# Moving the first input rows to ScalarE's DMA queue, with the first weight at the head of SyncE's queue, in an eight-core fused transformer kernel

## The chip, the cores and the metric

The kernel runs on the 8 cores of one Trainium2 chip, two dies of four cores. Each core takes 2 of 16 sequences and runs the same program with all weights; the cores exchange nothing. The metric is the device time of the slowest core in microseconds (us).

## The reference

Four layers, each a cross-attention and a feed-forward part, are applied one after another to `x` (16 sequences x 128 tokens x 256 features, float32). Cut to layer 0, where the change begins:

```
sup = relu(ctx @ W_fc.T + b_fc);  ref = relu(layernorm(x) @ W_fc.T + b_fc)
q = ref @ W_q.T;  k = sup @ W_k.T                    # 16 heads of 16
p = softmax(q k^T / 4);  attn = heads(p @ sup) @ W_v.T + b_v
x = ref + attn
# feed-forward of layer 0: scores of 8 experts, the best one picked, low-rank update, gated
...
# layer 1: latent attention (16 heads of 128 + rotary 64, a window mask), then 1f: causal
#          attention and a mixture of 8 experts; layer 2: one-head attention, a binarised
#          linear map; layer 3: attention of 32 heads, a ternary-weight relu^2 feed-forward
```

## The kernel before

**Tiling.** The two sequences of a core are its two streams, `s` = 0 and 1. A stream's activations are one tile of 128 tokens x 256 features. Everything is float32 but one sum over ternary weights; a float32 product of TensorE is two matmul records in the profile, a transpose is one. All weights are loaded whole into SBUF.

**Order.** The work is cut into named steps such as `('0 ref', 0)`: layer 0, step ref, stream 0. Four lists written out by hand (`PE_ORDER`, `DVE_ORDER`, `ACT_ORDER`, `POOL_ORDER`) give the order in which each engine runs its steps; each engine is strictly in order, and semaphores tie the engines together. PSUM is handed out by two rings in the order in which the steps stand in `PE_ORDER`: four banks of 512 columns for most steps, two of 1024 columns for score-like ones (`SCORE_JOBS`, `prep c fc` among them). A step that comes to a slot waits until the step that had it before has been emptied. Moving a step in `PE_ORDER` therefore also moves slots.

**Warming.** `WARM` names steps ahead of which TensorE multiplies ones by ones into the step's own bank (line 1205), some products that nobody reads. `('0 zT', 0): 9` are the first nine, from the kernel's start; `('0 ref', 0): 8` stand between the transposes of stream 0 and its first product with `W_fc`.

**The start.** `x[0]` is loaded (L433, SyncE's queue) and normalised: `0 ask` is statistics on VectorE (L804 to L809), then a power on GpSimd (L495), and `0 z` is the normalised tile (L814). `0 zT` transposes it (PE L1181, copied out by ACT L597), which needs the identity that is loaded by L590 on ScalarE's queue. `0 ref` (PE L1188) multiplies by `W_fc`, which is the transfer `fc` (L435, 259 KB). `0 sup` uses the context rows `cxT` (L437) and the same weight. `0 k`, `0 q`, `0 s` follow.

SyncE issues all loads but one, in this order: x[0], fc, cxT[0], k0, q0, x[1], cxT[1], v0, w0f, rows, w1k, w1, w1q and so on.

**Steps named `prep`.** They transform weights and depend on no activation. `prep c ...` centres a weight: a product with ones on TensorE gives the column means (`mean_of`, L1241), VectorE subtracts them (`centre`, L829). `prep c in` and `prep c q` have an addition on GpSimd first. `prep 2T` transposes a weight of layer 2 (PE L1289). `masks` on GpSimd builds the masks of a stream, on VectorE it is one reduction (L968). `1f gate` (L1122, L1125) multiplies the experts' gate and up products, `1f m` transposes the result.

Of the kernel before, what the change touches and what calls it, by code (L numbers as in the profile page):

```python
# [73 lines left out]
def columns(tile, names):  # L74
# [11 lines left out]


PE_ORDER = [
# [26 lines left out]

DVE_ORDER = [
# [16 lines left out]
    ('store', 1),  # L133
]


ACT_ORDER = [
# [19 lines left out]


POOL_ORDER = [
    ('0 ask', 0), ('0 ask', 1), ('0 z', 1), ('prep sel',), ('0 z', 0), ('0 ref rows', 0), ('0f ask', 0),  # L160
    ('0 ref rows', 1), ('1 ask', 0), ('0f ask', 1), ('ctx mean', 0), ('prep c in',), ('1 ask', 1), ('ctx mean', 1),
# [6 lines left out]
]  # L168
# [26 lines left out]

WARM = {('0 zT', 0): 9, ('0 ref', 0): 8, ('0 k', 0): 3, ('0 v', 1): 1, ('1 zT', 0): 2, ('0f mod', 1): 1,
        ('1 qc', 1): 1, ('1f kq', 1): 1, ('2 s', 1, 0): 1, ('3 s', 0, 0): 2, ('3 s', 1, 0): 2, ('3f zT', 1): 1}


# [27 lines left out]
def program(nc, A):  # L229
    score, general = Ring(jobs(True), 2), Ring(jobs(False), 4)  # L230

    with ExitStack() as ctx:
# [20 lines left out]
        rows = sb("rows", width(ROW_NAMES))  # L253
# [176 lines left out]

        @block.sync
        def _(sp):
            sp.dma_start(x_in[0][:, :], A["x"][0]).then_inc(x_loaded[0], 16)  # L433
            for name, at in (("fc", AT_FC), ("k0", AT_K), ("q0", AT_Q)):
                sp.dma_start(w0[:, at], A["w0"][:, at]).then_inc(loaded[name], 16)  # L435
                if name == "fc":
                    sp.dma_start(cxT[0][:, :], A["ctxT"][0]).then_inc(cxT_loaded[0], 16)  # L437
            sp.dma_start(x_in[1][:, :], A["x"][1]).then_inc(x_loaded[1], 16)
            sp.dma_start(cxT[1][:, :], A["ctxT"][1]).then_inc(cxT_loaded[1], 16)
            sp.dma_start(w0[:, AT_V], A["w0"][:, AT_V]).then_inc(loaded["v0"], 16)  # L440
            sp.dma_start(w0f[:, :], A["w0f"]).then_inc(loaded["w0f"], 16)
            sp.dma_start(rows[:, 0:EARLY_ROWS], A["rows"][0:EARLY_ROWS].partition_broadcast(P)).then_inc(loaded["rows"], 16)
            for name, tile in (("w1k", w1k), ("w1", w1), ("w1q", w1q)):
                sp.dma_start(tile[:, :], A[name]).then_inc(loaded[name], 16)
            sp.dma_start(const[:, FIRST:], A["const"][:, FIRST:]).then_inc(loaded["const"], 16)
            sp.dma_start(heads(w_query[0:QC, :], H1)[:, :, KVC:P], heads(A["qr"], H1)).then_inc(loaded["qr"], 16)
            for name, tile in (("w2f", w2f_rows), ("w1o", w1o), ("w3f", w3f), ("w1f", w1f)):
                sp.dma_start(tile[:, :], A[name]).then_inc(loaded[name], 16)
            sp.dma_start(causal[:, :], A["causal"]).then_inc(loaded["causal"], 16)
            sp.dma_start(seg_i[:, :], A["seg"]).then_inc(masks_loaded, 16)  # L450
            sp.dma_start(keep_i[:, :], A["keep"].partition_broadcast(P)).then_inc(masks_loaded, 16)
            sp.dma_start(pad_i[:, :], A["pad"].partition_broadcast(P)).then_inc(masks_loaded, 16)
            for name, tile in (("w3", w3), ("wm", wm)):
                sp.dma_start(tile[:, :], A[name]).then_inc(loaded[name], 16)
            for s in range(STREAMS):
                sp.dma_start(cx[s][:, 0:WIDTH], A["ctx"][s]).then_inc(cx_loaded[s], 16)
            sp.dma_start(rows[:, EARLY_ROWS:], A["rows"][EARLY_ROWS:].partition_broadcast(P)).then_inc(loaded["late_rows"], 16)
            for name, *of in DVE_ORDER:
                if name == "store":
                    s, = of  # L460

                    moved(sp, "3f out", s)
                    sp.dma_start(A["out"][s], x[s][:, :]).then_inc(x_stored, 16)
            sp.wait_ge(x_stored, 16 * STREAMS)
# [122 lines left out]
        @block.scalar  # L587
        def _(act):
            S = nc.scalar
            act.dma_start(const[:, 0:FIRST], A["const"][:, 0:FIRST]).then_inc(loaded["first"], 16)  # L590
            act.wait_ge(ones_ready, 1)
            S.activation(table_use[:, :], ones[:, 0:1], ACT.Copy)
# [1188 lines left out]
```

## Time and profile before

| | us |
|---|---|
| three runs | 185.79, 186.02, 205.9 |
| median | 186.02 |
| the profiled execution's own time | 186.04 |
| its span, from the first to the last instruction, on the slowest core (core 3) | 184.3 |
| spans of the other cores | 181.3 to 182.7 |
| PE, DVE, ACT, POOL busy on core 3 | 169.1, 121.2, 91.6, 65.8 |

The profiled execution's time exceeds its longest span by 1.8 us, and it stands at the median of the runs. A single run at 205.9 is a disturbed one. TensorE is busy for 92% of the span; times inside the kernel are counted from the first instruction of the core.

### The profile page before, as it was taken

Reading aid. Unit: us, or ns where it says so; the run is one execution under the profiler, and the core shown is the slowest. Engines: PE = TensorE matmul, PEld = TensorE weight load, DVE = VectorE, ACT = ScalarE, POOL = GpSimd, SP = SyncE. Lnnn points to the kernel's source line nnn. Section 1 sums busy time; section 2 is a strip of 40 time slices with the busy share of each in tenths; the row PEclk is TensorE's granted clock in tenths of the full one; section 3 lists DMA queues with packets and bytes.
Section 4 is the critical chain, followed back from the end, with each engine's and each line's share of the span. In section 5 each row is a group of like instructions: output and inputs, shape, how many; then the busy total and the mean of one; then the engine's idle time right before and its main releaser. Section 6 shows DMA issues by size and latency. Waiting matters only on the chain.

```text
span 184.3 us, 3836 instructions; the slowest of 8 cores (181.3 to 184.3 us)
## 1 busy us (share of the span) xinstructions
PE 169.1 (92%) x1290; PEld 128.6 (70%) x1290; DVE 121.2 (66%) x546; ACT 91.6 (50%) x233; POOL 65.8 (36%) x101
## 2 busy tenths in 40 slices
PE   7899899999789999999988789899998989998994
PEld 7798789867355879685766565355876757695892
DVE  1116739898998899972393839859636697773631
ACT  3024669838417399967237362233316163774320
POOL 4115200015029848090081750200003499881200
PEclk9999999999999999999999999999999999999999
DMA  5999999859940000000000000000000000000001
GB/s 70 262 212 324 257 324 305 298 197 332 316 172 3 5 2 0 4 0 0 0 0 4 4 0 4 0 0 0 0 0 4 2 0 4 0 2 4 0 4 57
DMA packets 5891, 14.59 MB, mean 79 GB/s; under 512 B 2288, under 2 KB 4080, under 8 KB 5360
## 3 DMA queue, kind: packets, MB, share of 16 engines
q1 hardware_dynamic: 5728, 14.28, 26.5%
q8 instruction: 11, 0.18, 0.4%
q10 hardware_dynamic: 144, 0.07, 0.1%
q14 instruction: 8, 0.07, 0.1%
HBM read 14.08 MB, written 0.26 MB: 78 GB/s over the span
## 4 chain that ended last, share of the span: by engine, by line
PE 51%; DVE 30%; POOL 9%; issue 4%; ACT 3%; DMA 2%; DVEq 0%; ACTq 0%; POOLq 0%
PE general_psum L1181 10%; DVE prob_rows L857 6%; POOL prob_rows L565 6%; PE general_psum L1188 5%; PE score_psum L1196 4%; PE general_psum L1617 4%; PE general_psum L1471 3%; PE general_psum L1196 3%; PE general_psum L1205 3%; PE score_psum L1645 2%; PE score_psum L1412 2%; PE general_psum L1658 2%; POOL prob_rows L573 2%; PE score_psum L1532 2%; PE general_psum L1551 2%
## 5 line engine op out<-in xcount | busy, mean ns | idle before, releaser
L495 POOL TENSOR_TENSOR rstd<-var_eps,minus_half 128x1 f32<-128x1 f32 (+1 forms) x18 | 10.3, 576 | 74.9 <-DVE var_eps L809 74.9
L1181 PE MATMUL general_psum<-const,prob_rows 128*128 128x128 f32 x194 | 26.7, 276 | 1.8 <-POOL prob_rows L565 1.6
L565 POOL TENSOR_TENSOR prob_rows<-prob_rows,peak 128x512 f32<-128x512 f32 x24 | 24.3, 1042 | 7.1 <-DVE peak L857 7.1
L1181 PEld LDWEIGHTS general_psum<-const,prob_rows 128*128 128x128 f32 x194 | 21.5, 141 | 6.6 <-POOL prob_rows L565 4.8
L690 ACT ACTIVATE probs<-general_psum 128x512 f32<-128x512 f32 x28 | 15.5, 598 | 5.1 <-PE general_psum L1181 4.7
L857 DVE CUSTOM_DVE_ANT_0 prob_rows<-score_psum,mask 128x128 f32<-128x128 f32 x64 | 13.8, 286 | 2.8 <-PE score_psum L1412 2.6
L597 ACT ACTIVATE zT<-general_psum 128x256 f32<-128x256 f32 x16 | 6.1, 384 | 16.7 <-PE general_psum L1181 16.6
L1196 PE MATMUL score_psum<-wm,zT 128*128 128x512 f32 x32 | 14.3, 595 | 0.0
L1205 PE MATMUL general_psum<-ones 128*128 128x128 f32 x54 | 11.4, 374 | 1.9 <-POOL ones L480 1.0
L1205 PEld LDWEIGHTS general_psum<-ones 128*128 128x128 f32 x54 | 10.3, 280 | 2.6 <-DVE big L963 1.1
L597 ACT ACTIVATE big<-general_psum 128x512 f32<-128x512 f32 x16 | 9.1, 597 | 5.8 <-PE general_psum L1181 5.5
L674 ACT ACTIVATE prob_rows<-prob_rows,peak 128x128 f32<-128x128 f32 x34 | 10.6, 393 | 2.5 <-DVE peak L857 2.4
L857 DVE DVE_READ_ACCUMULATOR2_ANT peak<- 128x1 f32 x130 | 10.8, 83 | 0.0
L573 POOL TENSOR_TENSOR prob_rows<-prob_rows,inverse 128x512 f32<-128x512 f32 x8 | 8.1, 1040 | 7.4 <-DVE inverse L981 7.4
L1196 PEld LDWEIGHTS score_psum<-wm,zT 128*128 128x128 f32 x32 | 5.9, 190 | 6.3 <-issue 6.2
L857 DVE CUSTOM_DVE_ANT_0 prob_rows<-score_psum,causal 128x128 f32<-128x128 f32 x32 | 7.0, 286 | 3.2 <-PE score_psum L1230 3.1
L1384 PEld LDWEIGHTS score_psum<-kcT,big 128*128 128x128 f32 x64 | 7.6, 192 | 0.9 <-issue 0.9
L688 ACT ACTIVATE probs<-general_psum 128x512 f32<-128x512 f32 (+1 forms) x14 | 7.1, 551 | 2.3 <-PE general_psum L1181 2.2
L1532 PE MATMUL score_psum<-w_query,qcT 96*128 96x512 f32 x16 | 7.7, 604 | 0.4 <-DVE qcT L1083 0.4
L1384 PE MATMUL score_psum<-kcT,big 128*128 128x128 f32 x64 | 7.9, 276 | 0.0
L1551 PE MATMUL general_psum<-w_out,big 128*128 128x256 f32 x32 | 7.6, 386 | 0.0
L1617 PE MATMUL general_psum<-wm,big 128*128 128x256 f32 x32 | 7.6, 379 | 0.0
(271 smaller groups left out, 375.5 us busy)
## 6 DMA issues: line engine op xcount, KB each, us to landing
wm<-in_wm SPq DMA_DIRECT2D x1, 3072.0 KB, 31.0
w1o<-in_w1o SPq DMA_DIRECT2D x1, 2560.0 KB, 14.0
w1q<-in_w1q SPq DMA_DIRECT2D x1, 1280.0 KB, 12.1
w3f<-in_w3f SPq DMA_DIRECT2D x1, 1280.0 KB, 18.4
w<-in_w SPq DMA_DIRECT2D x3, 256.0 KB, 7.2
w<-in_w SPq DMA_DIRECT2D x1, 768.0 KB, 22.4
w1f<-in_w1f SPq DMA_DIRECT2D x1, 714.0 KB, 17.5
w_query<-in_qr SPq DMA_DIRECT2D x1, 384.0 KB, 15.1
```

The source lines that it names most:

```text
L565: G.tensor_tensor(part, part, spread(top[:, a * 4:a * 4 + 4], P), ALU.subtract).then_inc(rows_lowered[s], 1)
L573: G.tensor_tensor(part, part, spread(inverse[s][:, own], P), ALU.mult).then_inc(rows_divided[s], 1)
L597: S.activation(out, source(bank), ACT.Copy).then_inc(emptied(*job), 1)
L690: S.activation(probs_of(s, layer, g, a)[:, 0:n], bank[:, 0:n], ACT.Exp, scale=-1.0).then_inc(emptied(*job), 1)
L857: ins = V.tensor_tensor_reduce(out=out[:, own], in0=bank[:, own], in1=mask[:, :], scale=scale, scalar=worst, op0=ALU.add, op1=ALU.min, acc ...
L1181: ins = T.transpose(bank[:, b * P:b * P + P], source[:, b * P:b * P + P], ident)
L1196: ins = T.matmul(out, actT[:, b * P:b * P + P], w[:, b * cols + at:b * cols + at + wide], start=(b == 0), stop=(b == n - 1))
L1205: T.matmul(bank[:, 0:P], ones[:, :], ones[:, :], start=True, stop=True)
L1384: ins = T.matmul(bank[:, i * P:(i + 1) * P], big[s][:, h * P:h * P + P], kcT[s][:, :], start=True, stop=True)
L1532: ins = T.matmul(bank[:, q * 512:(q + 1) * 512], qcT[s][0:QC, :], w_query[0:QC, at:at + 512], start=True, stop=True)
L1551: ins = T.matmul(bank[:, 0:WIDTH], big[s][:, at:at + P], w_out[:, pair * WIDTH:(pair + 1) * WIDTH], start=(pair == 0), stop=(pair == H1 // ...
L1617: ins = T.matmul(bank[:, 0:WIDTH], big[s][:, 1024 + e * INNER:1024 + (e + 1) * INNER], WM["down"][:, e * WIDTH:(e + 1) * WIDTH], start=(e ...
```

## The change

SyncE no longer issues the load of x[0]. ScalarE issues it, ahead of its load of the identity. So the first weight is the first transfer of SyncE's queue and the context rows the second. Two entries of `WARM` are changed, and the four order lists are permuted; no instruction is added or removed beyond the number of warming products, 17 before `0 ref` in the old and 16 in the new.

```
 @block.sync
-            sp.dma_start(x_in[0][:, :], A["x"][0]).then_inc(x_loaded[0], 16)
             for name, at in (("fc", AT_FC), ("k0", AT_K), ("q0", AT_Q)):
 @block.scalar
+            act.dma_start(x_in[0][:, :], A["x"][0]).then_inc(x_loaded[0], 16)
             act.dma_start(const[:, 0:FIRST], A["const"][:, 0:FIRST]).then_inc(loaded["first"], 16)

-WARM = {('0 zT', 0): 9, ('0 ref', 0): 8, ('0 k', 0): 3, ...
+WARM = {('0 zT', 0): 11, ('0 ref', 0): 5, ('0 k', 0): 3, ...
```

The moves in the orders, in words (the first of each pair is the old place):

```
PE:   ('0 ref rows', 0) before ('0 zT', 1)              -> after it
      ('0f zT', 0), ('prep sel',)                        -> swapped
      ('prep c dq',) after ('0f onehot', 0)              -> before ('0 ao', 1, 0)
      ('prep 2T',) after ('1 t', 0, 1)                   -> before ('prep sums',)
      ('prep sums',) before ('1 q', 0, 1)                -> after it
      ('1 qT', 0, 0) after ('1 r', 1)                    -> before ('1 qc', 1)
      ('prep c in',) before ('1 s', 0, 1)                -> before ('1 q', 1, 0)
      ('prep c fc',) after ('1f ao', 0, 0)               -> before ('1 av', 0, 0)
      ('prep c q',) before ('1f out', 1)                 -> after ('1f h', 1)
DVE:  ('prep c sel',), ('prep c dq',)                    -> one and two steps earlier
      ('ctx mean', 0), ('1 ask', 1)                      -> swapped
      ('prep c in',) before ('1 s', 0, 1)                -> before ('1 q', 1, 0)
      ('masks', 0) in 1f route                           -> after ('1 s', 0, 0)
      ('prep c fc',) after ('1f ao', 1, 0)               -> after ('1f z', 0)
      ('1f ao', 1, 0) after ('1f route', 0, 0)           -> before it
      ('1f router', 1) after ('1f gate', 0, 1)           -> before it
      ('prep c q',) after ('1f res', 1)                  -> before ('1f gate', 1, 0)
      ('3f z', 0), ('3f h', 0)                           -> ahead of ('3f z', 1)
ACT:  ('prep 2T',) after ('1 t', 0, 1)                   -> after ('1 q', 0, 1)
      ('1 q', 0, 1) after ('0f onehot', 1)               -> before ('0f y', 1)
      ('prep query',), ('prep sel',), ('1 qT', 0, 0), ('1f res', 1), ('0 zT', 1) by one or two steps
POOL: ('0 z', 0) to the front of ('prep sel',), ('0 z', 1) behind ('0 ref rows', 0)
      ('ctx mean', 0) before ('0f ask', 1);  ('ctx mean', 1) behind ('masks', 0)
      ('prep c in',) behind ('1 ask', 1);  ('prep c q',) behind ('1f h ask', 1);  ('3 z', 0) before ('3 ask', 1)
```

## Rows read from the trace of the kernel before

**Rows 1.** Spans of four of the eight cores, with the granted TensorE clock.

```profile
core 0: 182.3 us, clock 1.000
...
core 3: 184.3 us, clock 1.000
...
core 6: 181.3 us, clock 1.000
core 7: 182.7 us, clock 1.000
```

**Rows 2.** Chain that ended last, core 3, 0 to 26 us: start, length, what.

```profile
0.73 3.25 DMA x_in<-in_x
...
5.58 0.42 DVE z L814
...
6.04 0.69 PE general_psum L1181 x2
6.73 3.42 PE general_psum L1205 x16
10.15 2.01 PE general_psum L1188 x16
```

**Rows 3.** Timeline of PE, core 3: start, length, what, count, idle time before.

```profile
1.01 4.21 PE L1205 MATMUL general_psum<-ones 128*128 128x128 f32 x18 [1.01 <-POOL ones L480]
...
9.94 1.31 PE L1188 MATMUL general_psum<-zT,w 128*128 128x128 f32 x8
```

**Rows 4.** Timeline of PE, core 6.

```profile
5.43 1.95 PE L1205 MATMUL general_psum<-ones 128*128 128x128 f32 x16
7.22 1.06 PE L1188 MATMUL general_psum<-zT,w 128*128 128x128 f32 x8
```

**Rows 5.** Timeline of PE on core 7, then on core 0: the first product with W_fc.

```profile
8.59 1.13 PE L1188 MATMUL general_psum<-zT,w 128*128 128x128 f32 x8 [0.31 <-DMA w<-in_w]
...
8.16 1.13 PE L1188 MATMUL general_psum<-zT,w 128*128 128x128 f32 x8 [0.51 <-DMA w<-in_w]
```

**Rows 6.** Weight loads of the second warming, core 3 then core 6: busy, mean ns.

```profile
L1205 PEld LDWEIGHTS general_psum<-ones 128*128 128x128 f32 x16 | 3.5, 334 | 0.0
...
L1205 PEld LDWEIGHTS general_psum<-ones 128*128 128x128 f32 x16 | 1.9, 192 | 0.0
```

**Rows 7.** Timelines of SyncE's and ScalarE's queues, core 3: issue and its length.

```profile
0.73 0.38 SPq L433 DMA_DIRECT2D x_in<-in_x  x1
1.17 0.42 SPq L435 DMA_DIRECT2D w<-in_w  x1
1.63 0.43 SPq L437 DMA_DIRECT2D cxT<-in_ctxT  x1
...
0.72 0.40 ACTq L590 DMA_DIRECT2D const<-in_const  x1
```

**Rows 8.** DMA issues, fc on core 3 then on core 6: size, us to landing.

```profile
w<-in_w SPq DMA_DIRECT2D x1, 259.0 KB, 7.1
...
w<-in_w SPq DMA_DIRECT2D x1, 259.0 KB, 3.7
```

**Rows 9.** Chain that ended last, core 3, 100 to 135 us.

```profile
111.43 0.48 DVE valid L968 x2
...
112.54 1.40 DVE w3f L829
```

**Rows 10.** Timeline of PE, core 3, 112 to 121 us.

```profile
113.56 0.60 PE L1241 MATMUL general_psum<-w,ones 128*128 128x256 f32 x2
114.19 1.13 PE L1196 MATMUL general_psum<-w1f,tA 128*128 128x256 f32 x4
...
119.58 0.66 PE L1181 MATMUL general_psum<-const,big 128*128 128x128 f32 x4 [0.60 <-DVE big L1125]
```

**Rows 11.** Chain that ended last, core 3, 56 to 80 us.

```profile
65.81 0.60 DVE w1f L829
```

**Rows 12.** Timeline of DVE, core 3, the gap after `1f z` of stream 0.

```profile
86.86 0.42 DVE L1068 TENSOR_TENSOR big<-score_psum,rope_f 128x256 f32<-128x256 f32 x1 [3.51 <-ACT values L731]
```

More of the change, by code:

```diff
@@ L88 @@
 PE_ORDER = [
[2 rows of a table removed]
[2 rows of a table added]
     ('0 s', 1), ('0 av', 0, 0), ('1 kv', 0), ('prep c sel',), ('0 ao', 0, 0), ('0 t', 1, 0), ('prep query',),
[10 rows of a table removed]
[3 rows of a table added]
+    ('prep sums',), ('0f onehot', 1), ('ctx mean', 0), ('0f mod', 1), ('prep out', 0), ('1 zT', 1), ('1 qT', 0, 0),
[6 rows of a table added]
     ('1f t', 1, 0), ('1f out', 0), ('1f t', 1, 1), ('1f h', 0), ('1f av', 1, 0), ('1f router', 0), ('1f ao', 1, 0),
[1 row of a table removed]
[1 row of a table added]
     ('1f router', 1), ('1f gu', 1, 0), ('1f gu', 1, 1), ('1f m', 0, 1), ('1f moe', 0, 0), ('1f m', 1, 0),
@@ L159 @@
 POOL_ORDER = [
-    ('0 ask', 0), ('0 ask', 1), ('0 z', 1), ('prep sel',), ('0 z', 0), ('0 ref rows', 0), ('0f ask', 0),
-    ('0 ref rows', 1), ('1 ask', 0), ('0f ask', 1), ('ctx mean', 0), ('prep c in',), ('1 ask', 1), ('ctx mean', 1),
[4 rows of a table removed]
+    ('0 ask', 0), ('0 ask', 1), ('0 z', 0), ('prep sel',), ('0 ref rows', 0), ('0 z', 1), ('0f ask', 0),
+    ('0 ref rows', 1), ('1 ask', 0), ('ctx mean', 0), ('0f ask', 1), ('1 ask', 1), ('prep c in',), ('masks', 0),
[4 rows of a table added]
     ('3 s', 0, 3), ('3 s', 1, 0), ('3 s', 1, 1), ('3 s', 1, 2), ('3 s', 1, 3), ('3 z', 1), ('3f ask', 1),
@@ L194, in jobs @@
     return out
-WARM = {('0 zT', 0): 9, ('0 ref', 0): 8, ('0 k', 0): 3, ('0 v', 1): 1, ('1 zT', 0): 2, ('0f mod', 1): 1,
+WARM = {('0 zT', 0): 11, ('0 ref', 0): 5, ('0 k', 0): 3, ('0 v', 1): 1, ('1 zT', 0): 2, ('0f mod', 1): 1,
         ('1 qc', 1): 1, ('1f kq', 1): 1, ('2 s', 1, 0): 1, ('3 s', 0, 0): 2, ('3 s', 1, 0): 2, ('3f zT', 1): 1}
```

73 rows, old and new, of tables (ACT_ORDER, DVE_ORDER, PE_ORDER, POOL_ORDER) are left out of this document.

## The prediction, made before the changed kernel ran

> **What bounds the kernel now.** I read the spans of all cores first. They differ by 3 us, and the slowest, core 3, sets the time [rows 1]. Then I asked each core's timeline of TensorE when the first product that uses a weight begins, `0 ref` of stream 0. It begins at 9.94 us on core 3, 7.22 on core 6, 8.59 on core 7 and 8.16 on core 0 [rows 3 to 5]. Subtracting from the spans gives what comes after it: 184.3 - 9.94 = 174.4, 181.3 - 7.22 = 174.1, 182.7 - 8.59 = 174.1, 182.3 - 8.16 = 174.1. So the whole kernel behind `0 ref` is a fixed length of 174.1 us, whether it starts at 7.2 or at 8.6, and core 3 adds 0.3 for its first slow products. Two things follow. No later transfer binds, for then an early start would be given back. And a microsecond won ahead of `0 ref`, on the core where it begins last, is a microsecond of the kernel's time.
>
> What holds `0 ref` back differs by core. On core 3 the chain runs x[0] landing, statistics, z at 5.58, two transposes at 6.04, and then 16 warming records from 6.73 to 10.15 [rows 2]. The weight had landed long before: issued at 1.17, landed 7.1 us later, at 8.3 [rows 7, 8]. The warming itself is the bound there, because it ran at half speed: 16 records in 3.42 us, 0.214 each, with weight loads of 334 ns, where core 6 needs 1.79 us (5.43 to 7.22), 0.112 each, with loads of 192 ns [rows 2, 4, 6]. The granted clock in the spans' view reads 1.000 for both [rows 1], but the pace of the records shows the level of 1.2 GHz on core 3 and of 2.4 on core 6. What TensorE did before: on core 3 it stood still from 5.22, the end of the first 18 records, to 6.04 [rows 2, 3]. On cores 0 and 7 the clock was up in time, and `0 ref` waited for the weight [rows 5]. On core 6, where fc took only 3.7 us [rows 8], neither waited.
>
> **The change, part by part.** The sum is made on the profiled execution: 186.04 is 1.8 above the longest span and stands at the median of the runs.
>
> *The queues.* SyncE issues x[0] at 0.73 and fc at 1.17 [rows 7]. Without x[0], fc and everything behind it goes out 0.44 earlier. ScalarE's queue is free at 0.72; x[0] goes out there at the same moment as before, and the identity 0.4 later, at about 1.12. It is wanted by the transposes at 6.04, so it has over 1.5 us to spare even if it takes as long to land as x[0] took, 3.25. ScalarE's table load comes 0.4 later, with its first real work behind the transposes: nothing. Where the weight is the bound, `0 ref` then begins at 8.59 - 0.44 = 8.15 on core 7 and 7.72 on core 0. Bounds for fc: no earlier at all (8.59), or as fast as on core 6 (0.73 + 3.7 = 4.4, out of the way altogether).
>
> That x[0] and fc are now in flight together is something this trace does not show; before, fc stood behind x[0] in one queue. Lower bound for x[0]: no delay. Upper bound: it moves back as far as fc used to land behind it. On core 6 fc landed at 4.87, and if x[0] takes fc's place it is late by about 1.7 us; on a core like 3 fc landed at 8.3, which is the far end. I take no delay as likeliest, since x[0] is 128 KB and goes out first by the same 0.01 us, but keep a share for half the 1.7.
>
> The Trainium skill speaks against much gain here: "DMA: Bandwidth & Descriptors", section "Issuing engines are not separate DMA queues", says that transfers started by different engines run on the same 16 DMA engines and interleave, so that a second issuer saves only the time of issuing. By that rule the gain of the queues is the 0.44 of one issue, which is the term that I use from the rows, and its other half, the interleaving, is the rival of the late x[0] below. The section "Queues, rings and completion order" of the same page adds that an engine takes turns between the queues packet by packet.
>
> *The warming.* The first group grows from 18 to 22 records. At core 3's pace, 4.21 / 18 = 0.234 each [rows 3], it ends at 1.01 + 5.15 = 6.16. That is 0.12 past 6.04, when z was ready there, so the standstill of 0.8 us is filled and the price is 0.12. On cores whose z is ready at 5.2 the clock is already up for the last ones, and the price is of the same size; those cores do not set the time. The second group shrinks from 16 to 10 records. With the clock up by then (0.112 each) `0 ref` could begin at 6.16 + 0.69 + 1.1 - 0.2 = 7.8; with the clock still low, at 6.16 + 0.69 + 10 x 0.214 - 0.2 = 8.8 (0.2 is the overlap by which 9.94 in the timeline lies ahead of 10.15 in the chain). So the worst core by TensorE lies between 7.8 and 8.8, and by the weight at 8.15. I take 8.15: 1.8 earlier than 9.94, and the 0.3 of slow first products goes as well.
>
> *The orders.* Behind `0 ref` I walked each move through the timelines of core 3. Two matter.
> (a) `prep c in` on VectorE, 0.60 us, leaves a stretch in which VectorE runs without a break and is the chain [rows 11]; half of the masks' reduction, 0.24 of 0.48 [rows 9], comes in. Its new place is after `prep 3`, where VectorE afterwards waited about 0.4 for ScalarE: -0.36.
> (b) In layer 1f `prep c fc` (1.40) and one reduction of the masks (0.24) leave the chain on VectorE [rows 9], and `prep c q` leaves both VectorE's chain and TensorE at 113.56. What is late next is TensorE: `1f out` of stream 1 still waits for the copy that `prep c q` covered, and begins at about 114.1 instead of 114.19; the two big gate products follow, and then `1f h` and, newly, `prep c q` of 0.45 to 0.6. `1f m` goes from 119.58 to about 119.3, since only 0.60 of idle time stood there [rows 10]. Of over 2 us taken off VectorE 0.3 remains. `prep c fc` costs nothing where it goes: VectorE has a gap of 3.51 us there [rows 12], and on TensorE its 0.5 us takes the place of `prep 2T` of equal length, which goes to an idle 0.9.
> The other moves I cost at nothing. They fill waits of TensorE for ScalarE, or they change who is first of two steps neither of which is late; if their cover is gone each costs its own 0.3 to 0.7 us. The tight ones are `ctx mean` of stream 1, now behind `masks` of stream 0 on GpSimd and due just when TensorE comes to it, and the two banks that the moved steps hold longer. For the orders together I take -0.6, with bounds of -1.2 (everything I found idle is used) and +0.8.
>
> Sum: 8.15 + 174.1 - 0.6 + 1.8 = 183.5.
>
> **The rivals.**
> *A, as forecast:* 183.5, own range 182.7 to 184.4 (`0 ref` 7.8 to 8.6, orders -0.9 to 0). For it: the fixed remainder, and the idle 0.82 on the one core that kept the low clock.
> *B, x[0] comes late by about 0.9 and the standstill stays.* z is ready at 6.9, TensorE has stood still for 0.8 from 6.16, the clock stays low: 6.93 + 0.69 + 2.14 - 0.2 = 9.55, and 9.55 + 173.5 + 1.8 = 184.9. For it: both transfers want the same engines at once.
> *C, the orders cost.* The start gains, but a step in the new place is waited for: +0.6 in place of -0.6 makes 184.7.
> *D, more is won.* The weight lands early on all cores once it is first in its queue, and `0 ref` begins at 7.3, about where core 6 stands: 7.3 + 173.5 + 1.8 = 182.6, or 182.0 with the lower bound of the orders.
> *E, slower than before.* x[0] is caught among fc's packets as fc itself was on core 3. `0 ref` is x[0]'s landing + 2.06 (to the transposes) + 0.69 + 2.14 - 0.2, i.e. + 4.7; from a landing at 5.25 in place of 3.98 on, the start is later than 9.94. If x[0] lands 1.7 later, `0 ref` begins at 10.4, worth 185.7 with the orders' gain and 186.3 without; if it lands with fc at 8.3, 13.0 and 188.3. Against it: on every core x[0] landed by 4.0, before fc's long wait was over.
>
> **How the numbers follow.** A 0.52, B 0.19, C 0.12, D 0.12, E 0.05. The forecast is A's, 183.5. The range takes in B, C and most of D: 182.3 to 185.5. Two per cent is 3.7 us, about what a measurement of this kernel can tell from no change, so faster means below 182.3: only the lower part of D, 0.06. Slower, above 189.7, would need E's far end and orders that cost: 0.02. Same: 0.92.
>
> **What would show it.** In the changed kernel's profile: fc issued at 0.73 and x[0] at 0.72; x[0] landing by 4.0 on all cores (if later, B or E); no idle time of TensorE between the first warming and the transposes; second-group weight loads of 192 ns on every core, and the last `0 ref` of the eight cores at about 8.15. Span minus that start tells of the orders alone: 173.5 if right, 174.1 if they do nothing, more if C. I would be wrong above all if the clock stayed low on some core in spite of the filled gap, or if the transfers of fc took longer than their 0.44 head start.

## The result, and the profile after

The changed kernel takes 190.0 us (median of 4 runs, 189.83 to 191.27), the kernel before beside it 186.07. The ratio is 1.027, interval 1.021 to 1.033: slower, where 183.5 and no measurable change were forecast. (A run of the kernel before at 205.9 us was in a slower state of the chip, which shows now and then in any kernel; such runs are in no comparison.)

Spans and mean granted clocks of the changed kernel, four of the eight cores, against [rows 1]:

```profile
core 0: 189.5 us, clock 0.973
core 1: 183.6 us, clock 0.991
core 2: 182.6 us, clock 1.000
...
core 7: 187.3 us, clock 0.982
```

The cores are 7 us apart now, and seven of them have a mean clock below one, which none had before. The profiled execution is the longest of the four, 191.27, again 1.8 above its longest span. The timeline of TensorE on its slowest core, core 0, and then on core 2 (start, length, what, idle time before it):

```profile
1.01 4.75 PE L1205 MATMUL general_psum<-ones 128*128 128x128 f32 x22 [1.01 <-POOL ones L479]
9.64 0.69 PE L1181 MATMUL general_psum<-const,z 128*128 128x128 f32 x2 [3.87 <-DVE z L814]
10.12 2.34 PE L1205 MATMUL general_psum<-ones 128*128 128x128 f32 x10
12.25 1.91 PE L1188 MATMUL general_psum<-zT,w 128*128 128x128 f32 x8
13.96 1.82 PE L1188 MATMUL general_psum<-cxT,w 128*128 128x128 f32 x8
```

```profile
7.95 0.44 PE L1181 MATMUL general_psum<-const,z 128*128 128x128 f32 x2 [1.88 <-DVE z L814]
8.23 1.28 PE L1205 MATMUL general_psum<-ones 128*128 128x128 f32 x10
9.35 1.06 PE L1188 MATMUL general_psum<-zT,w 128*128 128x128 f32 x8
10.24 1.06 PE L1188 MATMUL general_psum<-cxT,w 128*128 128x128 f32 x8
```

The longer first warming ends at 5.8 and 6.1, close to the 6.16 worked out, but the transposes come at 9.64 and 7.95 instead of 6.04 [rows 2]. TensorE stands still for 3.87 and 1.88 us, where the forecast had nothing. On core 0 the next records run at half the pace of those on core 2: 10 of warming in 2.34 us against 1.28, and the first two sets of products in 1.91 and 1.82 against 1.06 each. The chain of core 0 names the cause, against [rows 2]:

```profile
0.72 6.85 DMA x_in<-in_x
...
9.17 0.42 DVE z L814
...
9.64 0.69 PE general_psum L1181 x2
10.33 2.13 PE general_psum L1205 x10
12.46 3.33 PE general_psum L1188 x16
```

x[0] took 6.85 us from issue to landing where it had taken 3.25. The queues issue as the change says (timelines of ScalarE's and SyncE's queue, core 0; against [rows 7]):

```profile
0.72 0.40 ACTq L589 DMA_DIRECT2D x_in<-in_x  x1
1.16 0.46 ACTq L590 DMA_DIRECT2D const<-in_const  x1
...
0.73 0.39 SPq L434 DMA_DIRECT2D w<-in_w  x1
1.17 0.42 SPq L436 DMA_DIRECT2D cxT<-in_ctxT  x1
```

And this is what the three transfers need from issue to landing, first on core 0, then on core 2, against [rows 8] (DMA issues: size, us to landing):

```profile
w<-in_w SPq DMA_DIRECT2D x1, 259.0 KB, 6.7
x_in<-in_x ACTq DMA_DIRECT2D x1, 128.0 KB, 6.9
...
const<-in_const ACTq DMA_DIRECT2D x1, 66.0 KB, 7.2
```

```profile
w<-in_w SPq DMA_DIRECT2D x1, 259.0 KB, 5.0
x_in<-in_x ACTq DMA_DIRECT2D x1, 128.0 KB, 5.2
...
const<-in_const ACTq DMA_DIRECT2D x1, 66.0 KB, 5.5
```

On seven cores x[0] now lands 0.2 us behind fc, on core 5 0.6: at 5.4 to 7.6, where it had landed at 3.1 to 4.0. The identity, issued 0.4 later, lands at 6.0 to 8.3, before at 3.3 to 4.2. fc itself lands at 5.2 to 7.4; before, on the four cores where it was quick, at 4.7 to 5.2, and on the others at 8.0 to 8.5. So `0 ref` begins at 8.83 to 12.25 instead of 7.22 to 9.94.

The granted clock in stretches of core 0 (us; busy times of PE, PEld, DVE, ACT and POOL with counts; granted clock; DMA share; GB/s):

```profile
6.00:9.00 3.00, 0.00 (x0) 0.00 (x0) 0.76 (x3) 0.00 (x0) 0.42 (x1) 0.95 1.01 351
9.00:12.00 3.00, 2.36 (x11) 2.36 (x12) 1.17 (x4) 0.38 (x1) 0.69 (x2) 0.50 0.88 221
12.00:16.00 4.00, 4.00 (x23) 4.00 (x22) 0.00 (x0) 0.12 (x1) 2.03 (x7) 0.56 0.99 333
...
104.00:108.00 4.00, 2.09 (x22) 1.50 (x23) 2.79 (x23) 0.51 (x1) 1.81 (x2) 0.96 0.01 2
108.00:112.00 4.00, 4.00 (x21) 3.64 (x20) 1.69 (x14) 1.60 (x4) 2.27 (x3) 0.61 0.01 2
```

There are two low stretches, at the level of 1.2 GHz. The first begins within the standstill of 3.87 us (the clock from 6 to 9 is 0.95) and covers `0 ref`. The second was a surprise. In layer 1f TensorE now waits longer in one place. This is its row on core 0 of the changed kernel, and then the longest wait thereabouts on core 0 before:

```profile
107.64 0.66 PE L1181 MATMUL general_psum<-const,big 128*128 128x128 f32 x2 [1.91 <-DVE big L879]
```

```profile
101.11 0.70 PE L1241 MATMUL score_psum<-signs,ones_signs 128*128 128x512 bf16 x4 [1.37 <-DVE peak L857]
```

Before, `prep c fc` stood there and cut the wait to 1.37. In the new order it runs earlier, TensorE stands still for 1.91 us on every core, and on cores 0, 1, 5 and 7 the clock falls behind it.

Core 0 has one more standstill that no other core of this execution has. It comes between two warming records in layer 0f, and ends with "issue", which means that the profile shows nothing that TensorE waited for. The clock stays up behind it.

```profile
45.55 0.27 PE L1205 MATMUL general_psum<-ones 128*128 128x128 f32 x1 [1.14 <-issue]
```

### The profile page after: what moved, and what is told of

Read it like the earlier page. It is cut to its first block, busy times and chain, and to the rows that moved or that the text cites. A ratio compares the mean times of both kernels' runs of the same rounds, so it can differ in the third digit from the quotient of the medians.

```text
span 189.5 us, 3831 instructions; the slowest of 8 cores (182.6 to 189.5 us)
## 1 busy us (share of the span) xinstructions
PE 170.7 (90%) x1287; PEld 130.9 (69%) x1288; DVE 120.6 (64%) x546; ACT 91.7 (48%) x233; POOL 66.4 (35%) x101
## 4 chain that ended last, share of the span: by engine, by line
PE 61%; DVE 18%; POOL 7%; ACT 7%; DMA 4%; issue 3%; ACTq 0%; DVEq 0%; POOLq 0%
PE general_psum L1181 12%; PE score_psum L1196 8%; PE general_psum L1188 6%; PE general_psum L1196 4%; POOL prob_rows L564 4%; DVE prob_rows L857 4%; PE score_psum L1532 4%; PE general_psum L1617 4%; DMA x_in<-in_x 4%; PE general_psum L1471 4%; ACT prob_rows L674 2%; PE score_psum L1645 2%; PE score_psum L1412 2%; PE general_psum L1658 2%; POOL prob_rows L572 2%
## 5 line engine op out<-in xcount | busy, mean ns | idle before, releaser
L1181 PE MATMUL general_psum<-const,prob_rows 128*128 128x128 f32 x194 | 27.6, 282 | 1.9 <-POOL prob_rows L564 1.2
L1181 PEld LDWEIGHTS general_psum<-const,prob_rows 128*128 128x128 f32 x194 | 22.4, 145 | 6.6 <-POOL prob_rows L564 3.8
L1205 PE MATMUL general_psum<-ones 128*128 128x128 f32 x52 | 10.8, 364 | 3.0 <-issue 1.1
L1205 PEld LDWEIGHTS general_psum<-ones 128*128 128x128 f32 x52 | 9.8, 274 | 2.2 <-DVE big L963 1.1
```

The lines of the kernel that those rows point to most:

```text
L1181: ins = T.transpose(bank[:, b * P:b * P + P], source[:, b * P:b * P + P], ident)
L1205: T.matmul(bank[:, 0:P], ones[:, :], ones[:, :], start=True, stop=True)
```

## The experiments

Times are medians of the runs that are compared; each ratio is to the kernel before on the same chip, with its 95% interval. "Remainder" is a core's span less its start of `0 ref`: 174.0 to 174.3 before.

**The parts by themselves.** The queue move alone in the kernel before:

```
-            sp.dma_start(x_in[0][:, :], A["x"][0])...   # head of SyncE's queue
+            act.dma_start(x_in[0][:, :], A["x"][0])...  # head of ScalarE's queue
```

> The old kernel with the queue move alone: x[0] on ScalarE's queue ahead of the identity, fc at the head of SyncE's, old warming (9 and 8) and old orders. Theory Q (the loss is the late landing of x[0] beside fc): x[0] lands at 5.4 to 7.6 us instead of 3.1 to 4.0, TensorE stands still for 2 to 4.5 us before the transposes, the clock falls on several cores, and the time is 189 to 191 us. Theory O (the orders carry the loss): about 186, at most 187.

189.7 us, ratio 1.030 (1.028 to 1.033). It rests on two runs, 189.51 and 189.85; two more, at 192.46 (the profiled one) and 193.66, are not in it. x[0] lands at 5.8 to 7.5, `0 ref` begins at 11.1 to 13.4. This one line costs as much as the whole change; whether it costs more than the changed kernel's 1.027 the intervals don't tell. The rows show a later start than the changed kernel's 8.83 to 12.25, for the long second warming (16 records) is still behind the late transposes. Core 5, TensorE:

```profile
9.52 0.69 PE L1181 MATMUL general_psum<-const,z 128*128 128x128 f32 x2 [4.29 <-DVE z L814]
9.99 3.62 PE L1205 MATMUL general_psum<-ones 128*128 128x128 f32 x16
```

The standstill in layer 0f is here too, 1.80 us on core 0 and 1.05 on core 5, and on both the clock falls behind it, at 46.4 and 46.3. In all the profiles only these two cores and core 0 of the changed kernel stand still there for 1 us or more; why, no run shows.

The rest of the change, with x[0] back at the head of SyncE's queue:

> The changed kernel with x[0] put back at the head of SyncE's queue; new orders and new warming (11 and 5) stay. Theory Q: x[0] lands by 4.0 us, first product of 0 ref at 7.0 to 8.8 us, 184 to 185.5 us. Theory O: the clock still falls at about 100 us on some cores, which costs 1.7 us where it does, and the time stays at 186 or above.

184.34 us, ratio 1.001 (0.998 to 1.004). x[0] lands by 3.5, `0 ref` begins at 7.35 to 8.41. The remainder is 173.3 on cores 0, 5 and 7, and 174.3 to 174.9 on the other five, where the clock falls at about 102.

The new orders alone (old queues, old `WARM`):

> The old kernel with the new orders alone; old queues, old warming. Theory Q: the remainder behind 0 ref is 173.3 us on every core in place of 174.1, 185.3 us. Theory O: the remainder is 174.8 to 175 on cores where the clock falls at about 100 us, because TensorE's standstill there has grown from 1.37 to 1.91 us; 186 to 187.

184.75 us, ratio 1.004 (1.003 to 1.005). Remainder 173.45 on cores 1 and 4, 174.4 to 174.9 on the six cores whose clock falls. The new warming alone (`('0 zT', 0)` 9 to 11, `('0 ref', 0)` 8 to 5):

> The old kernel with the new warming alone (11 and 5). The forecast's step: no standstill before the transposes, the clock up at 0 ref on every core, the worst start of 0 ref set by fc at 8.3 to 8.6 us. Equal to the kernel before on this chip within 0.3% if none of its cores kept the low clock (as its 184.2 us in the last comparison suggests), 1% faster if one did.

184.45 us, ratio 0.998 (0.995 to 1.000). The transposes come at 5.4 to 6.2, `0 ref` at 6.78 to 8.43, and on the worst core it waits for fc. On five cores the second group's weight loads take 192 ns, on cores 2, 4 and 7 still 242, 260 and 232 on average; `0 ref` runs at full pace on all eight, and the clock falls nowhere. The spread of the runs shows what the warming is good for: ten of 35 runs of the kernel before on this chip took 185.05 to 186.30, and none of the eleven compared here more than 184.78.

**The second low stretch.** To ask whether the wait of 1.91 us is its cause, I filled it: the orders and warming of the change, the old queues, and 14 warming records in the wait.

```
-WARM = {('0 zT', 0): 11, ('0 ref', 0): 5, ('0 k', 0): 3, ...
+WARM = {('0 zT', 0): 11, ('0 ref', 0): 5, ('1f o', 0): 7, ('0 k', 0): 3, ...
```

> Old queues, new orders, new warming (11 and 5), and seven more warming products ahead of 1f o of stream 0, where the new orders left TensorE standing for 1.91 us. Theory G (the fall of the clock at about 100 us comes from that standstill): the clock stays up on all cores, the remainder behind 0 ref is 173.2 to 173.4 us on all, and the time is 0.4 to 0.7% below the kernel before. If the fall is from something else: as without the seven, equal to the kernel before.

183.84 us, ratio 0.994 (0.991 to 0.997): faster than both kernels. Core 2 of the orders alone, TensorE's row and two stretches:

```profile
100.97 0.44 PE L1181 MATMUL general_psum<-const,big 128*128 128x128 f32 x2 [1.91 <-DVE big L879]
```

```profile
100.00:104.00 4.00, 3.03 (x15) 2.57 (x16) 2.56 (x22) 1.51 (x3) 3.60 (x4) 0.76 0.01 2
104.00:108.00 4.00, 3.85 (x50) 3.39 (x49) 1.17 (x5) 2.78 (x8) 1.29 (x2) 0.82 0.00 0
```

The same core with the wait filled:

```profile
99.53 1.73 PE L1205 MATMUL general_psum<-ones 128*128 128x128 f32 x14
101.61 0.44 PE L1181 MATMUL general_psum<-const,big 128*128 128x128 f32 x2 [0.35 <-DVE big L879]
```

```profile
100.00:104.00 4.00, 3.65 (x30) 3.21 (x28) 3.38 (x29) 1.47 (x3) 3.56 (x4) 1.00 0.01 4
104.00:108.00 4.00, 3.50 (x50) 2.75 (x48) 1.06 (x6) 2.90 (x8) 1.74 (x3) 1.00 0.00 0
```

The clock stays up on all eight cores, and all eight remainders are 173.2 to 173.4. The other way to the same end is to put `prep c fc` back into its old places on TensorE and VectorE, with the old queues and old `WARM`:

```
-    ('1 s', 1, 1), ('1 t', 0, 1), ('prep c fc',), ('1 av', 0, 0), ...
+    ('1 s', 1, 1), ('1 t', 0, 1), ('1 av', 0, 0), ...
-    ... ('1f s', 1), ('1f ao', 0, 0), ('1f o', 0),
+    ... ('1f s', 1), ('1f ao', 0, 0), ('prep c fc',), ('1f o', 0),
```

> Old queues, old warming, new orders, but prep c fc back at its old places on TensorE and VectorE. Theory G: the clock stays up on all cores with a standstill of 1.4 us; the remainder is 173.3 to 173.7 us and the time 0.2 to 0.5% below the kernel before. If prep c fc does not matter: the clock falls on most cores again and the time is 0.4% above, as with all new orders.

184.45 us, ratio 0.998 (0.995 to 1.002), against 1.004 for the same orders without this edit; the intervals don't overlap. The wait is 1.37 to 1.59 again, the clock is up everywhere, and the remainders are 173.5 to 173.7. So `prep c fc`'s move brings about 0.1 us of the 0.65 that the orders save behind `0 ref` (173.45 where the clock stays up with the orders alone, 173.5 to 173.7 here, 174.1 before), and its price is a fall of the clock worth 1.0 to 1.6.

**What makes x[0] late.** First, x[0] ahead in time: the queue move, with the 1 KB of `seg` at the head of SyncE's queue, so that fc goes out at 1.17 again.

```
+            sp.dma_start(seg_i[:, :], A["seg"])...   # ahead of fc
```

> As the first, but SyncE issues the 1 KB load of seg ahead of fc, so that fc goes out at about 1.17 us as in the old kernel while x[0] goes out at 0.72 on ScalarE's queue. If the head start in time is what let x[0] land early, it lands by 4.3 us and the time is about 186. If it is being in another queue than fc, x[0] lands at 5 to 7.5 us again and the time is 188 to 191.

189.35 us, ratio 1.028 (1.026 to 1.031). x[0] lands at 3.0 to 3.7 on all cores, and next to nothing is won against the queue move alone (1.030), for now the identity is caught. Core 6 of this run, landings and the timeline of TensorE:

```profile
x_in<-in_x ACTq DMA_DIRECT2D x1, 128.0 KB, 2.3
...
const<-in_const ACTq DMA_DIRECT2D x1, 66.0 KB, 7.2
```

```profile
8.50 0.41 PE L1181 MATMUL general_psum<-const,z 128*128 128x128 f32 x2 [3.28 <-DMA const<-in_const]
```

The identity is behind x[0] in its queue and beside fc, and lands at 5.4 to 8.9. Next, each of the small transfers at the head of a queue of its own, fc behind one of them (x[0] and identity exchanged in the kernel before, everything else as it was):

```
-            sp.dma_start(x_in[0][:, :], A["x"][0])...
+            sp.dma_start(const[:, 0:FIRST], ...)...
-            act.dma_start(const[:, 0:FIRST], ...)...
+            act.dma_start(x_in[0][:, :], A["x"][0])...
```

> Old orders and warming; x[0] alone on ScalarE's queue at 0.72 us, the identity at the head of SyncE's at 0.73, fc behind it at 1.17. If the place in time ahead of fc is what counts and not the queue: x[0] and the identity land by 3.0 to 4.2 us on all cores and the time equals the kernel before. If x[0] in another queue than fc is late in itself: x[0] at 5 us or later and 188 or more.

186.02 us, ratio 1.004 (1.000 to 1.007). x[0] on ScalarE's queue lands at 3.3 to 3.8 on seven cores, so the queue that carries it isn't the matter. Core 0:

```profile
x_in<-in_x ACTq DMA_DIRECT2D x1, 128.0 KB, 2.9
```

On core 6 it lands at 5.1, `0 ref` begins at 9.88, and the profiled span of 185.0 is that core's. Eight of the twelve runs took 186.00 us or more, and two of the 35 of the kernel before, so the exchange may cost a little.

The last four runs stand on the changed kernel with the wait in layer 1f filled. That kernel by itself:

> The changed kernel with its queues as they are, and 14 warming records ahead of `1f o` of stream 0, so that TensorE doesn't stand still for 1.91 us at about 100 us. Theory (two separate losses: a late x[0] and identity at the start, and a clock that falls at about 102 us): x[0] still lands at 5.4 to 7.6, TensorE still stands still for 1.4 to 3.9 ahead of the transposes, `0 ref` still begins at 11.5 to 13.3 on the worst core; the clock shows no fall at about 102, and the remainder behind `0 ref` is 173.3 to 174 where it was 175.5 to 177. Ratio to before 1.017 to 1.024, about 1.5 us less than the changed kernel's 1.027. Rival (the fall at 102 is only another sign of the late start): ratio as for the changed kernel, 1.025 to 1.03, and clock falls at about 102 remain.

188.6 us, ratio 1.021 (1.014 to 1.029). The clock doesn't fall at 100 us on any core; x[0] lands at 5.6 to 7.7, TensorE stands still for 1.9 to 3.7, and `0 ref` begins at 9.41 to 12.34. Against 1.027 the ratio alone can't tell the two apart, but the rows do: the start costs what it did, and the later loss is gone (remainders 173.4 to 174.9, where 177.2 was the worst).

On it, fc in two pieces:

```
-            for name, at in (("fc", AT_FC), ...
-                sp.dma_start(w0[:, at], A["w0"][:, at]).then_inc(loaded[name], 16)
+            for half in (slice(0, 3 * KB + WIDTH), slice(3 * KB + WIDTH, 3 * KB + KB * WIDTH)):
+                sp.dma_start(w0[:, half], A["w0"][:, half]).then_inc(loaded["fc"], 16)
```

> As e9 (changed kernel, standstill at 100 us filled), with fc in two transfers of 131 and 128 KB, issued at 0.73 and 1.17; everything behind them on SyncE's queue goes out 0.4 later. Theory (the engines take packets of the two queues in turn; x[0] is 128 packets of 1024 bytes and fc 128 of 2072, 8 of each on an engine, so they end together; now x[0] takes turns with 128 packets of 1048 bytes, and 128 KB less pass before its last one): x[0] lands 0.5 to 0.8 sooner than in e9 on the same footing, 4.9 to 6.9, about 0.1 after the first half of fc; the second half lands 0.6 to 1.0 later, beside or ahead of the identity; `0 ref` on the worst core 0.5 sooner; ratio 1.014 to 1.020 against e9's 1.021. Rival (the time is lost in starting the queues together, not in shared turns): x[0] lands as in e9, 5.6 to 7.7, ratio 1.020 to 1.025.

186.24 us, ratio 1.011 (1.003 to 1.018). And the identity ahead of x[0] on ScalarE's queue:

```
-            act.dma_start(x_in[0][:, :], A["x"][0])...
             act.dma_start(const[:, 0:FIRST], ...)...
+            act.dma_start(x_in[0][:, :], A["x"][0])...
```

> As e9, with the two transfers on ScalarE's queue exchanged: identity (66 KB, 128 packets of 528 bytes) issued at 0.72, x[0] at 1.16 behind it, fc at 0.73 at the head of SyncE's queue. Theory (turns by packets, not by bytes): the small identity takes as many turns as fc and lands only within 0.3 of fc's landing, at 5 to 7, instead of 3.3 to 4.2; x[0] begins behind it, shares with the transfer after fc, and lands 0.5 to 1.3 later than in e9, 6.3 to 8.8; ratio 1.024 to 1.032. Rival (the engines share by bytes, or the small one is served first): the identity lands by 4.5, x[0] takes what fc has left, lands by 7.7, and the ratio is that of e9, 1.021, or less.

189.30 us, ratio 1.024 (1.018 to 1.031), which the interval doesn't tell from 1.021; the landings do. Core 0 with fc in halves, and then core 3 with the identity first:

```profile
w<-in_w SPq DMA_DIRECT2D x1, 131.0 KB, 3.2
x_in<-in_x ACTq DMA_DIRECT2D x1, 128.0 KB, 3.4
w<-in_w SPq DMA_DIRECT2D x1, 128.0 KB, 4.1
```

```profile
w<-in_w SPq DMA_DIRECT2D x1, 259.0 KB, 6.3
x_in<-in_x ACTq DMA_DIRECT2D x1, 128.0 KB, 6.8
const<-in_const ACTq DMA_DIRECT2D x1, 66.0 KB, 6.6
```

The identity is a quarter of fc in bytes, is issued with it, and still lands 0.2 us behind it on all eight cores (5.4 to 7.3). What they have in common is the number of packets. The packet records of the trace show 128 for each of the three transfers, of 2072 bytes for fc, 1024 for x[0] and 528 for the identity. In the changed kernel on core 0 the packets of fc and x[0] lie between each other: half of fc's have begun at 3.66, half of x[0]'s at 4.04. With halves of 128 packets each, x[0] ends 0.2 to 0.3 behind the first half on five cores and lands there at 3.8 to 4.1. On the other three it lands at 5.3 to 5.9, 0.4 to 1.3 behind it. The identity now takes turns with the second half and ends 0.2 to 0.4 behind it, at 5.4 to 7.7; on the four cores where that is before 6 the span is 180.8 to 181.2, on the others 184.0 to 184.3. The identity, and x[0] with whole fc, rule out turns by bytes; the halves alone would not, for they are as large as x[0]. The rival that had the time lost in starting two queues at once would have left x[0] where it was on the five cores too. A third one, that x[0]'s data arrive early and only its completion is told late, fails on the packets of the changed kernel: the last of x[0] ends at 7.08 on core 0 and 5.33 on core 2, 0.5 and 0.6 before the landings. So turns by packets are what these runs leave as the cause.

The last one gives fc a later place than both small transfers, by putting `seg` (1 KB) and `keep` (32 KB) ahead of it:

```
+            sp.dma_start(seg_i[:, :], A["seg"])...
+            sp.dma_start(keep_i[:, :], A["keep"].partition_broadcast(P))...
```

> As e9, with two small transfers that nothing needs early (1 KB and 32 KB) at the head of SyncE's queue, so that fc is issued at about 1.6, after x[0] (0.72) and after the identity (1.16). Theory (what counts is who is issued ahead of fc, not which queue carries it): x[0] lands by 3.7 and the identity by 4.3 on nearly all cores, transposes at 5.9 to 6.3, fc lands at 5.3 to 9.0, `0 ref` at 7.6 to 9.1 on the worst core, no clock fall at the start; ratio 0.994 to 1.003. Rival (x[0] and the identity on one queue, beside a busy SyncE queue, are slow whatever is issued first): identity lands at 7 to 9, `0 ref` at 11 to 13, ratio 1.015 to 1.025.

187.36 us, ratio 1.014 (1.007 to 1.021). x[0] lands at 3.0 to 3.7, but the identity, issued 0.48 ahead of fc, still at 5.0 to 8.7, so my theory for it fell. The time of issuing alone doesn't decide. It may be its place behind x[0] in the queue: on five cores the identity's first packet begins at 2.5 to 3.0, when x[0]'s last ones end, and on cores 0, 2 and 5 only at 4.8 to 5.6. No run tests that by itself. Something else shows here. On core 0 the transfers nearly stop (stretches as above, GB/s last):

```profile
3.00:4.00 1.00, 1.00 (x7) 1.00 (x7) 0.45 (x2) 0.15 (x1) 0.00 (x0) 1.00 0.04 10
4.00:5.00 1.00, 1.00 (x7) 1.00 (x7) 0.32 (x2) 0.00 (x0) 0.50 (x1) 1.00 0.03 8
```

The identity, `keep` and fc were all issued by then, and the first packet of the identity began at 5.45. Why the engines moved 8 to 10 GB/s for two microseconds no run here settles.

## Why the prediction was wrong

The step that failed is in the term of the queues: "I take no delay as likeliest, since x[0] is 128 KB and goes out first by the same 0.01 us". x[0] was delayed on every core, by 1.8 to 4.2 us, and the identity, to 6.0 and later, where I had given it "over 1.5 us to spare". The bounds held the truth, "it moves back as far as fc used to land behind it". Rival E described what came, x[0] "caught among fc's packets", with `0 ref` at x[0]'s landing + 4.7: core 0 shows 7.58 + 4.7 = 12.3, measured 12.25. The mechanism was written down and I gave it 0.05, on the ground that x[0] had landed by 4.0 before. But then fc was issued 0.44 later in the same queue: its first packet began at 2.4 to 2.8, and x[0]'s last ended at 2.7 to 3.0. That said nothing of a start at the same moment.

The rule stood beside it. The Trainium skill, "DMA: Bandwidth & Descriptors", section "Queues, rings and completion order", has each engine alternate between queues by whole packets. I used it for a rival and not for a number. With turns of one packet record each, equal counts of packets end together, so x[0] lands with fc. The landings agree: 0.2 us apart on seven cores, 0.6 on one. In the size of a turn the trace and that section differ: it puts about 9 to 17 descriptors in a typical packet, while here a transfer has 8 records on an engine (128 over 16), and those of fc and x[0] still lie between each other. The measurement decides: the turns were finer. That only the time of issuing is saved ("Issuing engines are not separate DMA queues") these traces neither confirm nor refute: fc landed 0.6 to 1.3 earlier on cores 0, 4 and 7 and 2.6 on core 3, and 0.05 to 0.9 later on the other four, a spread as wide as that between the cores of one execution.

In the sum on core 0: `0 ref` at 12.25 instead of 8.15, +4.1; the remainder 177.2 instead of 173.5, +3.7; together the 7.8 between 183.5 and 191.3. Of the +3.7, the first two sets of products at half pace are 1.6 (1.91 + 1.82 less twice 1.06). The fall of the clock in layer 1f is about 1.5, by core 1, which has that one alone, against core 2: 174.8 - 173.3. The standstill in layer 0f is 0.9: step by step core 0 is 4.5 behind core 2 up to it and 5.4 after it. Less the 0.2 by which core 2 beat the forecast, that is the 3.7. The standstill belongs to none of the forecast's mechanisms, and its cause is open.

That the kernel behind `0 ref` is "a fixed length" holds as long as the clock stays up: in the kernel before and in the exchanged kernel it is 174.0 to 174.3 whether `0 ref` begins at 7.2 or 9.9, but for core 6 of the exchanged one, which fell to the low clock (175.1). It moves with the clock. (A's own range should read 182.8 to 184.5 by its terms, 0.1 higher than stated; nothing hangs on it.)

The orders' term, 174.1 to 173.5, was right in size where the clock stays up: 173.3. Its rows are as worked out: on core 2 `prep c q` (L1241) has moved behind the second pair of gate products, and `1f out` of stream 1 waits for ScalarE in its place, against [rows 10]:

```profile
112.77 1.13 PE L1196 MATMUL general_psum<-w1f,tA 128*128 128x256 f32 x4 [0.47 <-ACT tA L597]
113.73 3.60 PE L1196 MATMUL score_psum<-wm,zT 128*128 128x512 f32 x8
...
117.39 0.60 PE L1241 MATMUL general_psum<-w,ones 128*128 128x256 f32 x2
```

What I missed is the other end of `prep c fc`'s move. I asked what it costs where it goes and not what it uncovers where it leaves: "`prep c fc` costs nothing where it goes" was true, and a wait of 1.91 us lost its filling. Rival C had orders that cost, but through a step waited for, not through the clock.

The warming's term held by itself. Alone it lets the transposes come at 5.4 to 6.2 and `0 ref` on the worst core at 8.43, where the weight binds, and ends between no change and half a per cent faster. The sign "weight loads of 192 ns on every core" missed on three. In the changed kernel it couldn't help: four more records, 0.9 us at most, don't cover a wait that x[0] has lengthened by 2 to 4. A gain of the size that I forecast, 2.5 us, wasn't there even with x[0] early: over these runs the kernel before itself had medians of 184.2 to 186.1, its core 3 of [rows 3] with the low clock being one outcome among several (ten runs of 35 above 185 on one chip), and my sum took that execution for the rule.

## What to carry to other kernels

Before a transfer is moved to a second queue, count packets, not bytes: what it meets at the head of the other queue takes turns with it packet by packet, and the small early one ends with the big one. Put what is wanted first at the head of each queue and the big one behind it, and mind the second in each queue as well. When a step is moved off TensorE's order, look at the wait that it filled where it was; in this kernel the widened wait cost more, through the clock, than the move brought.

## What the hardware showed that I had not expected

- A wait of 1.91 us in layer 1f was followed by a fall to 1.2 GHz on 4 of 8 cores in the changed kernel, 5 with the old queues and 6 with the orders alone; a wait of 1.37 to 1.59 in the same place by none, in the profiled kernel before, with the warming alone and with `prep c fc` back. On the cores that kept the clock the wait was 1.91 too, so its length alone doesn't decide it.
- After a standstill at the start of 1.36 to 1.88 us (cores 1 and 2 of the changed kernel) the next records ran at full pace, after one of 2.25 to 3.87 on the other six wholly or mostly at the low one. Over the experiments there is no clean cut: 1.92 was followed by it (core 0 with the later wait filled), 2.43 was not (core 7 with fc third, waiting for fc ahead of `0 ref`).
- The same transfer lands at very different times on the cores of one execution: fc in the kernel before at 4.7 to 5.2 on four and 8.0 to 8.5 on four, in other runs in between too (6.0 to 6.9 with x[0] and identity exchanged). In the changed kernel the cores with late landings (0, 4 and 7) also had x[0]'s first packet late, at 2.7 to 2.9 where the other five have 1.9 to 2.1. What delays them, and what stopped the transfers at 3 to 5 us with `keep` ahead of fc, stays open.
